# Moving key sums, turned maxima and projections between PSUM banks in a two-layer attention kernel

**Trace summary.** One profiled execution on the slowest core, in us unless ns is written; L12 is line 12 of the kernel. 1 busy time (PEld: TensorE's weight loads), 2 busy tenths in 40 slices (PEclk: granted clock), 3 DMA queues, 4 the chain that ended last, 5 costly groups with the idle time before them and its releaser, 6 DMA issues.

```text
span 626.5 us, 18043 instructions
## 1 busy us (share of the span) xinstructions
PE 597.2 (95%) x6877; PEld 459.3 (73%) x6877; DVE 437.9 (70%) x666; ACT 319.5 (51%) x481; POOL 332.4 (53%) x405
## 2 busy tenths in 40 slices
PE   5999999999999999999999999999999999999997
PEld 3767767779767767779777777776896776777786
DVE  6667777754777777764776777777367777777373
ACT  2655555640656555551465555555255565565242
POOL 6246665684266665584123566667534566665420
PEclk9999999999999999999999999999999999999999
DMA  5013433251003422351001243334300242223201
GB/s 185 17 29 97 121 100 91 77 149 30 17 24 97 124 77 68 79 158 34 1 1 35 56 126 96 100 86 123 87 18 18 53 118 67 71 76 88 69 1 35
DMA packets 67160, 45.41 MB, mean 72 GB/s; under 512 B 7408, under 2 KB 63728, under 8 KB 67120
## 3 DMA queue, kind: packets, MB, share of 16 engines
q1 hardware_dynamic: 65856, 44.07, 25.4%
q10 hardware_dynamic: 1184, 0.41, 0.2%
q0 software_dynamic: 80, 0.39, 0.2%
HBM read 10.76 MB, written 0.52 MB: 18 GB/s over the span
## 4 chain that ended last, share of the span: by engine, by line
PE 91%; DVE 3%; ACT 2%; issue 2%; DMA 1%; ACTq 0%
PE pv L612 18%; PE score_t L569 16%; PE score_t L485 12%; PE score L684 10%; PE score L554 7%; PE score_t L598 6%; PE score_t L490 5%; PE score_t L588 5%; PE proj L485 5%; PE proj L490 2%; PE score_t L579 1%; PE score L485 1%; DVE neg_wide L1077 1%; PE proj L812 1%; PE pv L812 1%
## 5 line engine op out<-in xcount | busy, mean ns | idle before, releaser
L422 POOL TENSOR_TENSOR key_sum<-probs_t 128x512 f32<-128x512 f32 x128 | 162.8, 1283 | 139.2 <-ACT probs_t L881 139.2
L1077 DVE TENSOR_REDUCE neg_wide<-score 128x4 fp32r<-128x1024 f32 x128 | 156.1, 1220 | 67.5 <-PE score L554 67.5
L881 ACT ACTIVATE probs_t<-score_t 128x1024 f32<-128x1024 f32 x128 | 125.8, 1024 | 59.2 <-PE score_t L588 59.2
L1085 DVE RECIPROCAL inv_rows<-score_t 128x256 f32<-128x256 f32 x64 | 112.4, 1757 | 39.6 <-PE score_t L598 39.2
L612 PE MATMUL pv<-probs_t,v_pair 128*32 128x256 f32 x2048 | 122.3, 379 | 0.0
L892 ACT ACTIVATE heads_t<-pv 128x512 f32 (+1 forms) x64 | 38.2, 597 | 135.8 <-PE pv L612 135.8
L432 POOL TENSOR_TENSOR heads_t<-heads_t,inv_wide 128x512 f32 (+1 forms) x64 | 82.0, 1281 | 22.4 <-ACT heads_t L892 15.1
L612 PEld LDWEIGHTS pv<-probs_t,v_pair 128*32 128x32 f32 x2048 | 64.9, 110 | 33.4
L569 PE MATMUL score_t<-q_hi,k_lo 64*128 64x256 f32 x512 | 80.9, 303 | 7.6 <-ACT max_rows L886 3.4
L569 PE MATMUL score_t<-q_hi,k_hi 64*128 64x256 f32 x512 | 75.0, 279 | 0.0
L569 PE MATMUL score_t<-q_lo,k_hi 64*128 64x256 f32 x512 | 74.8, 278 | 0.0
(11 more groups left out here) (124 smaller groups left out, 916.4 us busy)
## 6 DMA issues: line engine op xcount, KB each, us to landing
v_pair<-v_sb SPq DMA_DIRECT2D x64, 256.0 KB, 2.7
inv_wide<-inv_rows SPq DMA_DIRECT2D x256, 64.0 KB, 2.0
wq_raw<-in_wq_dram SPq DMA_DIRECT2D x8, 256.0 KB, 3.6
wo_sb<-in_wo_dram SPq DMA_DIRECT2D x32, 64.0 KB, 2.0
wv_raw<-in_wv_self_dram SPq DMA_DIRECT2D x4, 256.0 KB, 4.0
wk_raw<-in_wk_self_dram SPq DMA_DIRECT2D x4, 256.0 KB, 4.9
w_up_raw<-in_w_up_dram SPq DMA_DIRECT2D x4, 256.0 KB, 3.2
wv_raw<-in_wv_cross_dram SPq DMA_DIRECT2D x4, 192.0 KB, 2.6
```

The source lines that it names most:

```text
L422: pool.tensor_tensor(key_sum[:, b], p[:, :, 0, :], p[:, :, 1, :], ALU.add).then_inc(key_summed, 1)
L881: nc.scalar.activation(probs_t[:, b].rearrange("p h k q -> p (h k q)"), score_t[:, (b % 2) * 1024:(b % 2 + 1) * 1024], ACT.Exp).then_inc(e ...
L1077: nc.vector.tensor_reduce(to, score[:].rearrange("p (h s k) -> p h s k", h=2, k=seq), AX.X, ALU.max, negate=True).then_inc(maxed, 1)
L1085: nc.vector.reciprocal(inv_rows[:, c, :], score_t_bank[0][:, 0:2 * P]).then_inc(inverted, 1)
```

**Starting point.**

| what | value |
|---|---|
| time, median of 3 runs (lowest, highest) | 628.63 us (627.67, 628.91) |
| the profiled execution: its time, its span | 628.27 us, 626.5 us |
| TensorE busy | 597.2 us (95%), granted clock 0.999 |
| VectorE busy | 437.9 us (70%) |
| ScalarE, GpSimd busy | 319.5 us, 332.4 us |
| reciprocal L1085 | 64 times, 1757 ns each |
| TensorE idle before L569 for max_rows | 3.4 us in 4 waits |
| TensorE idle before L485 for the residual x_sb (L1053) | 1.7 us in 2 waits |
| TensorE idle before L485 for exponentials | 5.1 us in 24 waits |

**Reference program.**

```python
def _attention(x, cond, wq, wk, wv, wo, bo):
    q = (x @ wq).reshape(B, Sq, N_HEADS, D_HEAD)
    k = (cond @ wk).reshape(B, Sk, N_HEADS, D_HEAD)
    v = (cond @ wv).reshape(B, Sk, N_HEADS, D_HEAD)
    attn = jnp.einsum('bqhd,bkhd->bhqk', q, k) * scale
    attn = jax.nn.softmax(attn, axis=-1)
    out = jnp.einsum('bhqk,bkhd->bqhd', attn, v).reshape(B, Sq, N_HEADS * D_HEAD)
    return out @ wo + bo
h = _layernorm(x, g1, b1)
x = _attention(h, h, wq1, wk1, wv1, wo1, bo1) + x
h = _layernorm(x, g2, b2)
x = _attention(h, cond, wq2, wk2, wv2, wo2, bo2) + x
h = _layernorm(x, g3, b3)
a, gate = jnp.split(h @ w_ff1 + b_ff1, 2, axis=-1)
x = a * jax.nn.gelu(gate, approximate=False) @ w_ff2 + b_ff2 + x
```

**Patch.** The key sums go to score_t bank 2 and wait for the odd batch's exponentials. The turned maxima go to bank 0, in the opening visits to pv's bank, and in the closing one to proj's. In the loop the queries are projected first, into proj, and the keys second, into score_t bank 1, behind the wait for the even batch's exponentials; the opening keeps keys first. The transposed scores of the even batch wait for all low parts projected so far (count 2c+4, before 2c+3), no longer for the reciprocal, which the odd batch's scores wait for now. The first opening visit turns its maxima ahead of the transposed scores, the second waits for them only before the shift. The MLP's first gate product goes to proj's bank and waits for no residual. The first split of the value weights holds its subtraction back until the first norm is scaled.

```diff
--- before.py
+++ after.py
@@ -172,8 +172,8 @@
 
         K0, Q0, K1, Q1 = range(4)
 
-        def which_of(j):
-            return 1 - j % 2
+        def which_of(j, first=False):
+            return 1 - j % 2 if first else j % 2
 
         def proj_n(n, j):
             return n * 4 + j
@@ -196,6 +196,10 @@
         def gated(L, j):
 
             return hidden_done, L * (halves * hidden_tiles) + j + 1
+
+        def gate_bank(j):
+
+            return proj_bank if j == 0 else score_bank[(j + 1 - j // hidden_tiles) % 2]
 
         def half_cols(c):
             return slice(c * half, (c + 1) * half)
@@ -367,13 +371,15 @@
             pool.dma_start(rows_all[:], rows.rearrange("a n -> (a n)").partition_broadcast(P)
                            ).then_inc(rows_loaded, 16)
 
-            def split(hi, lo, raw, link, done):
+            def split(hi, lo, raw, link, done, behind=None):
 
                 pool.tensor_copy(hi, raw).then_inc(link[0], 1)
                 pool.wait_ge(*link)
+                if behind is not None:
+                    pool.wait_ge(behind, tiles_half)
                 pool.tensor_tensor(lo, raw, hi.bitcast(F32), ALU.subtract).then_inc(done, 1)
 
-            def split_wv(L, kind, part):
+            def split_wv(L, kind, part, behind=None):
                 k_rows = P if kind == "self" else ctx_width
                 n = att_n(L, kind)
                 at = slice(part * 512, (part + 1) * 512)
@@ -381,7 +387,7 @@
 
                 pool.wait_ge(v_made, n * v_chunks + 1)
                 split(wv_hi[0:k_rows, at], wv_lo[0:k_rows, at], wv_raw[0:k_rows, at],
-                      (wv_link, n * 2 + part + 1), wv_split)
+                      (wv_link, n * 2 + part + 1), wv_split, behind)
 
             def split_up(L):
                 pool.wait_ge(w_up_loaded, (L + 1) * 32)
@@ -465,7 +471,7 @@
                 scale_heads(last, pairs - 1, 1)
 
             for part in range(2):
-                split_wv(0, "self", part)
+                split_wv(0, "self", part, xn_ready if part == 0 else None)
             pool.wait_ge(wqk_loaded, 64)
             split_pair(0, "self", 0)
             pool.wait_ge(rows_loaded, 16)
@@ -526,11 +532,11 @@
 
             def project_qk(kind, n, j, first=False):
 
-                which, c = which_of(j), j // 2
+                which, c = which_of(j, first), j // 2
                 k_rows, s_hi, s_lo = (P, h_hi, h_lo) if which == 0 or kind == "self" else (ctx_width, ctx_hi, ctx_lo)
                 if j < 2:
 
-                    pe.wait_ge(pair_split, n * 2 + (1 + j + 1))
+                    pe.wait_ge(pair_split, n * 2 + (1 + j + 1 if first else 3))
                 if not first:
 
                     pe.wait_ge(qk_lo_out, proj_n(n, j) - 1)
@@ -571,10 +577,9 @@
                                                  start=(kt == 0 and part == 0), stop=False, skip_group_check=True)
                 return m
 
-            def turn_maxima(n, c, to_bank):
+            def turn_maxima(n, c, to):
 
                 pe.wait_ge(maxed, step_n(n, 2 * c + 2))
-                to = score_t_bank[to_bank]
                 for s in range(seq_tiles):
                     m = nc.tensor.matmul(to[0:head_dim + 2, s * P:(s + 1) * P],
                                          neg_wide[:, s, :], ident_r[:], start=True, stop=True, skip_group_check=True)
@@ -595,7 +600,7 @@
                 for r in range(2):
                     for j in range(4):
                         s, hh = j // 2, j % 2
-                        m = nc.tensor.matmul(score_t_bank[0][32 * j:32 * (j + 1), r * P:(r + 1) * P], ones[:],
+                        m = nc.tensor.matmul(score_t_bank[2][32 * j:32 * (j + 1), r * P:(r + 1) * P], ones[:],
                                              key_sum[:, 2 * c + r, hh, s * P:(s + 1) * P],
                                              start=True, stop=True, skip_group_check=True)
                 m.then_inc(sum_made, 1)
@@ -624,29 +629,32 @@
                     score_rows(*after)
                 if not opening:
                     pe.wait_ge(exped, step_n(n, 2 * c) - 1)
-                if values is None:
-                    pe.wait_ge(inverted, visit_n(n, c) - 1)
                 if not (opening or closing):
-                    pe.wait_ge(rows_out, visit_n(n, c) + 1)
-                    pe.wait_ge(qk_lo_out, proj_n(n, 2 * c + 3))
+                    if not late:
+                        pe.wait_ge(rows_out, visit_n(n, c) + 1)
+                    pe.wait_ge(qk_lo_out, proj_n(n, 2 * c + 4))
                 else:
                     pe.wait_ge(qk_lo_out, proj_n(n, 2 * c + 2))
                 if opening:
+                    pe.wait_ge(qk_lo_out, proj_n(n, 4))
+                    turn_maxima(n, c, pv_bank)
                     for j in (v_chunks - 4, v_chunks - 3):
                         pe.wait_ge(*v_out_by(values, j))
                 score_keys(n, 2 * c)
                 if opening:
-                    for j in (v_chunks - 2, v_chunks - 1):
-                        pe.wait_ge(*v_out_by(values, j))
-                    turn_maxima(n, c, 2)
                     score_rows(*after)
-                if opening or closing:
+                if opening or late or closing:
                     pe.wait_ge(rows_out, visit_n(n, c) + 1)
                 shift(n, 2 * c)
                 if late:
                     score_rows(*after)
                 if not opening:
                     pe.wait_ge(exped, step_n(n, 2 * c))
+                if values is None:
+                    pe.wait_ge(inverted, visit_n(n, c) - 1)
+                if opening:
+                    for j in (v_chunks - 2, v_chunks - 1):
+                        pe.wait_ge(*v_out_by(values, j))
                 score_keys(n, 2 * c + 1)
                 shift(n, 2 * c + 1)
                 if after is not None:
@@ -654,13 +662,13 @@
 
             def project_visit(kind, n, c):
 
+                project_qk(kind, n + 1, 2 * c)
                 pe.wait_ge(exped, step_n(n, 2 * c) + 1)
-                project_qk(kind, n + 1, 2 * c)
                 project_qk(kind, n + 1, 2 * c + 1)
 
             def weigh_visit(n, c, first=False):
 
-                pe.wait_ge(exped, step_n(n, 2 * c + 3))
+                pe.wait_ge(exped, step_n(n, 2 * c + 4))
                 sum_keys(n, c)
                 if not first:
                     pe.wait_ge(heads_out_done, visit_n(n, c))
@@ -670,8 +678,8 @@
 
                 score_visit(n, c, (n, 2) if c == 0 else (n + 1, 0), values)
                 project_visit(kind, n, c)
-                pe.wait_ge(exped, step_n(n, 2 * c + 1) + 1)
-                turn_maxima(*((n, 1) if c == 0 else (n + 1, 0)), 3)
+                turn_maxima(*((n, 1) if c == 0 else (n + 1, 0)),
+                            pv_bank if values is not None and c == 0 else score_t_bank[0])
                 if values is None or c == 1:
                     weigh_visit(*((n, 0) if c == 1 else (n - 1, 1)), values is not None)
 
@@ -748,8 +756,7 @@
                 last = pair_n(L, kind, pairs - 1)
                 score_visit(last, 0, (last, 2))
                 weigh_visit(last - 1, 1)
-                pe.wait_ge(exped, step_n(last, 2))
-                turn_maxima(last, 1, 3)
+                turn_maxima(last, 1, proj_bank)
                 score_visit(last, 1, None)
                 weigh_visit(last, 0)
                 pe.wait_ge(wo_loaded, (n + 1) * 128)
@@ -771,7 +778,7 @@
 
                 def operands(f, which):
                     j = c * hidden_tiles + f
-                    to = score_bank[(j + 1 - c) % 2] if which == 1 else up_bank[j % 4]
+                    to = gate_bank(j) if which == 1 else up_bank[j % 4]
                     at = slice(which * hidden + f * P, which * hidden + (f + 1) * P)
                     return to, False, data, (w_up_hi[:, at], w_up_lo[:, at])
 
@@ -781,6 +788,8 @@
                         if c == 1:
                             pe.wait_ge(*gated(L, j - 4))
                     elif j == 0:
+                        pass
+                    elif j == 2:
                         pe.wait_ge(residual_done, L * (3 * halves) + halves + 2)
                     elif f == 1:
                         pe.wait_ge(h_full_ready, ln_n(L, "mlp", c) + 1)
@@ -866,11 +875,12 @@
                     act.wait_ge(v_made, n * v_chunks + j + 2)
                     nc.scalar.activation(v_part(j), v_bank(j), ACT.Copy).then_inc(v_out_act, 1)
 
-            def qk_high(n, j, banks=qk_bank):
-
-                which, c = which_of(j), j // 2
+            def qk_high(n, j, first=False):
+
+                which, c = which_of(j, first), j // 2
                 act.wait_ge(qk_made, proj_n(n, j) + 2)
-                nc.scalar.activation(qk_hi[which][:, half_cols(c)], banks[which], ACT.Copy,
+                nc.scalar.activation(qk_hi[which][:, half_cols(c)],
+                                     (qk_bank_first if first else qk_bank)[which], ACT.Copy,
```

(47 more changed lines are left out.)

**Estimate beforehand.** The prediction took TensorE as nearly always busy in the loop, with VectorE closing its period. Its terms summed as 628.6 + 19 - 5 = 643 us; it forecast 642 us, 8 times in 10 between 633 and 649, slower 0.90.

**After the run.** The kernel now needs 2.7% more time.

The changed kernel takes 645.97 us (645.73 to 646.10) against 628.77 us, a ratio of 1.0274 with a 95% interval of 1.0256 to 1.0292: slower by 17.2 us. The profiled execution took 646.1 us, its span is 644.3 us.

What follows compares the result with a forecast made beforehand.

Steps and rivals of the forecast that it cites:

- The loop: Eight-pair loop: transposed scores wait for k_lo behind the reciprocal, 0.36 us a visit, 52 visits, +19 us.
- the 0.54 us: Loop, k_lo behind the reciprocal on VectorE: transposed scores start some 0.54 us later, turning the 6.84 us interval into 7.38.
- the two intervals of before: Loop, between starts of transposed scores: 6.84 us grows to 7.38; 7.20 loses a 0.21 us exponentials wait, closing at about 7.38.
- The closings: Closing visits of the attentions: they lose the reciprocal's wait without gaining k_lo's, 0.2 us saved four times.
- The start: First norm's scalings, 3.80 us beside the weight split, 1.11 undisturbed: holding back the split's subtraction saves about 2.4 us.
- The gate's first product: MLP gate's first product: it no longer waits for the residual, saving up to 1.7 us in two layers.
- The openings: Second visit of each attention: scores wait for k_lo where they waited for the turned maxima; counted as zero.
- The strongest way to the other side: Loop: if k_lo hid, only bank waits go, 0.3 us a visit, ending at 610 us; faster 0.07, same 0.03.

**Why the prediction was right, and where its terms were off.**

The forecast was slower, 642 us between 633 and 649, for this reason: by the new order of projections the low part of the keys (k_lo) comes behind the reciprocal on VectorE, and the transposed scores that overwrite its bank must wait for it. The measured time is 646.0 us against 628.8 us, and that mechanism is the main cause. With nothing altered but VectorE's order, both low parts ahead of the reciprocal, the changed kernel took 612.2 us; with the projections alone back to keys first it took 615.6 us. TensorE waited 26.4 us in 56 waits for k_lo, and 5.5 us in 4 with the low parts ahead. That the total came within 4 us is partly luck: two terms were wrong by 6 and 7 us in opposite directions.

**The loop, 0.36 us a visit forecast, 0.23 us measured.** The forecast had it at 52 visits, +19 us. 48 of them lie between the 1st and the 13th reciprocal of each attention, so +17.3 us there, and +10.9 us were measured. The mechanism was right, the size too large. The step that failed is the 0.54 us by which the scores were said to start later, which I took as the distance from the reciprocal's end to the low part's end, with the hand-over to TensorE unchanged. Before, the scores started 0.22 and 0.32 us behind the reciprocal's end (84.76 + 1.76 to 86.74; 91.86 + 1.76 to 93.94). After, they start 0.14 and 0.05 us behind k_lo's end (86.12 + 0.63 to 86.89; 93.42 + 0.63 to 94.10). So reciprocal's start to scores grew by 0.47 and 0.28 us, and the visit takes 7.24 us, not 7.38. That the two intervals of before, 6.84 and 7.20 us, would close at nearly one value came true: from reciprocal to reciprocal it is 7.30 and 7.20 us in turn, and the stretch from the scores to the next reciprocal is 4.85 us now (86.89 to 91.74), where the slower visit had 5.12.

**The closings, +0.6 us forecast, +7.8 us measured.** The forecast is -0.8 us for a wait that falls away and +1.4 us for the four visits left of the 52. The rest was missed: I did not follow the other end of the move, that sums in bank 2 must wait for the odd batch's exponentials. In the loop two projections hide that. In the closing none stand between, and the sums waited 0.88 and 1.12 us. With the closing sums alone back in bank 0 the changed kernel took 641.9 us, 4.1 less; of the 1.96 us that each closing had lost, two regained 1.33 us and two 0.83. Most of the remaining 0.63 us is again the wait for k_lo: with both low parts ahead of the reciprocal as well, the first closing visit fell from 6.02 to 4.90 us. The loop, 6.4 us too large, and the closings, 7.2 us too small, cancelled.

**The start, -2.4 us forecast, -1.6 us measured.** The scalings of the first norm fell from 3.80 to 1.33 us, and the first product started 2.36 us earlier (12.76 before, 10.40 after), as forecast. It waited 1.03 us for the held-back split, but before it had waited 0.93 us for h_hi (the high half of the normed rows), so that wait took next to nothing. The gain went one step later, into work that now runs on VectorE beside the rest of the split: a step of the second half's norm took 1.13 us and the low half h_lo 1.00 us, where it took 0.69 before. The products with h_lo started 1.79 us earlier (16.34 and 14.55), and the first self-opening cost 0.2 us of that. The timeline after:

```profile
7.51 1.33 DVE L1034 TENSOR_SCALAR xn<-x_sb,mean_var,rstd 128x128 f32<-128x128 f32 x4
...
8.99 1.26 POOL L380 TENSOR_TENSOR wv_lo<-wv_raw,wv_hi 128x512 fp32r<-128x512 f32 x1 [1.00 <-DVE xn L1034]
...
10.40 0.77 PE L491 MATMUL score_t<-wv_lo,h_hi 128*128 128x512 f32 x1 [1.03 <-POOL wv_lo L380]
...
11.07 1.13 DVE L1022 TENSOR_TENSOR newton<-half_root,rstd 128x4 f32<-128x4 f32 x1
...
13.50 1.00 DVE L1055 TENSOR_TENSOR h_lo<-h_full,h_hi 128x512 fp32r<-128x512 f32 x1
```

The Trainium skill, in SBUF — State Buffer, section "SBUF: two separate sides", says that VectorE, in a two-port mode or with two inputs in SBUF against a GpSimd operation that reads SBUF, and GpSimd take a shared port pair by an exclusive lock, for a whole instruction each. The trace agrees with that rule: the four scalings took 3.80 us among GpSimd's four split operations and 1.33 us beside a single one.

**The gate's first product, -1.7 us forecast; about 0.4 us for each of two layers.** The wait for the residual is gone, but the products' low halves need h_lo, the low half of the normed rows, which VectorE makes behind the residual (L496 starts at 308.07, and h_lo ends at 307.33 + 0.68). So most of the head start is waited off one step later: from the last output projection to the second gate product it is 3.00 us (305.63 to 308.63), where it was 3.39 (297.26 to 300.65).

**The openings, zero forecast; about +0.2 us in each of two self-attentions, +0.6 to +0.7 us in each of two cross-attentions.** The maxima are turned ahead of the transposed scores now, and VectorE has not taken them yet in a cross opening. The timeline after:

```profile
174.56 1.22 DVE L1088 TENSOR_REDUCE neg_wide<-score 128x4 fp32r<-128x1024 f32 x1
...
175.92 0.30 PE L584 MATMUL pv<-ident_r,neg_wide 128*66 128x128 f32 x2 [0.61 <-DVE neg_wide L1088]
```

**The strongest way to the other side**, k_lo hidden by another order on VectorE (both low parts ahead of the reciprocal), was put at 610 us. Built, it took 612.2 us, and 607.8 us with the closing sums in bank 0 as well. The 612.2 us are near 610 by two errors again: the loop's visit shrank by 0.43 us (7.02 to 6.59), not by 0.3, and the closings lost 3.7 us that the estimate did not have.

The wait for k_lo could not simply be weakened. The Trainium skill, in PSUM — Partial Sum Buffer, section "PSUM bank collisions raise a hardware error", asks for semaphores by bank and 32-partition quadrant, not by address; the operation that makes k_lo reads the whole of a bank that the scores overwrite. No run here tries a weaker wait, nor an order of the scores in which the products for the other bank go first.

**What to carry to other kernels.**

When a bank changes hands, list both ends: whom the new tenant must wait for, and whose readout now holds the old one up. Then look at the order inside the reader's own queue: the short operation that frees a bank belongs ahead of the long one that frees nothing urgent; here moving one 0.69 us instruction ahead of one of 1.76 us in each visit was worth 34 us of 646. And check such a move at the loop's edges, where the work that hides its wait is absent.

**What the runs showed of the hardware.**

In the loops TensorE started 0.22 and 0.32 us behind the recorded end of a reciprocal (kernel before), and 0.14 and 0.05 us behind that of a scalar_tensor_tensor (changed kernel), each time with the same matmul. The operation on VectorE alone does not make the difference. With the closing sums in bank 0, the wait for a reciprocal is the last one ahead of the scores of the second closing visit, as the wait for k_lo is in the changed loop, and there the scores start 0.14 us behind the reciprocal's end:

```profile
134.57 1.75 DVE L1098 RECIPROCAL inv_rows<-score_t 128x256 f32<-128x256 f32 x1
...
136.46 0.39 PE L575 MATMUL score_t<-q_hi,k_lo 64*128 64x256 f32 x2 [0.51 <-DVE inv_rows L1098]
```

In the loop of the kernel before, two further waits stood in TensorE's program between the wait for the reciprocal and the scores; that they cost the difference is a guess that no run tests. An end and a hand-over are thus not to be added as if the second were a constant.
